# One load of tile numbers instead of two tables in the edge pass of a graph layer, and a group's offset behind the message product

## The chip, the cores and the metric

The kernel runs on one core of one Trainium2 chip. The metric is the time of one execution on the device in microseconds (us). The core's engines are TensorE (PE in the profile), VectorE (DVE), ScalarE (ACT), GpSimd (POOL) and SyncE (SP). Each has its own stream of instructions, worked off in order by its sequencer; an engine waits for another by semaphores.

## What is computed

A layer on 6250 nodes with 256 channels, and 200000 edges sorted by their target: a graph attention of 8 heads with an edge term, added to a linear-attention block and its feed-forward part, and then a feed-forward part with 8 experts of which each node takes one. The change is in the graph attention:

```python
h = (x @ W.T).reshape(n, H, D)
alpha = jnp.einsum('ehd,hd->eh', h[src], a_src) + jnp.einsum('ehd,hd->eh', h[dst], a_dst)
enc = jax.nn.relu(edge_attr @ edge_W.T + edge_b).reshape(-1, H, D)
alpha = alpha + jnp.sum(enc * h[dst], axis=-1)
alpha = jnp.where(alpha >= 0, alpha, 0.2 * alpha)
amax = jax.ops.segment_max(alpha, dst, num_segments=n)
ex = jnp.exp(alpha - amax[dst])
denom = jax.ops.segment_sum(ex, dst, num_segments=n)
attn = ex / jnp.maximum(denom[dst], 1e-10)
out = jax.ops.segment_sum(h[src] * attn[..., None], dst, num_segments=n)
```

## The kernel before

The edges are cut into segments of 512 (391 used), the nodes into 50 tiles of 125. An item is one segment beside one tile that it touches. Since the edges are sorted by target, going from an item to the next is a step either of the segment or of the tile, so there are 391 + 49 = 440 items, and item n has segment s and tile t with n = s + t. Two rows of a table in SBUF, `items`, hold s and t of every item (row 0 and row 1, 456 numbers each); row 2 holds step numbers for POOL.

The edge pass is one software pipeline that is written out for all 440 items plus 16 steps of run-out. In step k each engine does a part of several items, in a fixed order; `stepped`, which PE raises once a step behind the matmul of L1036, starts the step on the others. Items are handled in groups of four (G = EB = 4), and the softmax over a group (running maximum, exponent, offset) is spread over steps 6 to 15 after the group's first item.

- ScalarE, in step k: `e_relu` (enc, two activations, L763), in some steps a group's activation (L787, L791, L797, L798, L803), `keep_asrc` of item k-1 (L768, L769: it waits for the gathered rows, `rows_in`), `m_dt` of item k-12 (L773, writes dtile), `m_oneh` of item k-13 (four activations dist, L780, and one, oneh, L783, which waits for dist), `load_item` of item k+3 (L747, L749: three DMAs, issued from ScalarE's queue) and `next_tile` (L752 to L757: one more DMA where the tile changes, 49 times).
- PE: the tile's rows to the edges (L1046), the sum of messages (`m_sum`, L1105), the sum over a head (L1068), the group's small matmuls (L1080 to L1098) and the next item's edge term (L1036).
- VectorE: `m_acc` (adds bank 6 to the tile's sum, L1561), `g_scale` (L1547, first item of a group), `e_prod` (prod, L1475), the group's scans, `e_onehot` (L1468), and `m_msg` (the message product, L1553, of item k-14). The offset of a group is made by `g_delta` (L1535, ahead of the message product) and `g_delta2` (L1539, behind it), both in the step of the group's first message product; both messages and offset wait for `ex_kept`, which ScalarE raises at L798.
- POOL gathers the source rows, four indirect DMAs per segment (L530), into a ring of 16 segments; SP loads indices, penalties and links.

Segment and tile numbers are brought into an engine's registers by `item_regs` (L361 to L366), which loads consecutive numbers of a row of `items`; such a load is a TENSOR_LOAD at L364 in the profile. Once a group, ScalarE loads at the end of a step with k mod 4 = 3: segments of items k+4 to k+7 (`s_next`), tiles of items k+3 to k+7 (`t_next`, five), segments and tiles of items k-11 to k-8 (`s_dt`, `t_dt`). VectorE loads at the start of a step with k mod 4 = 0: tiles from item k+1 (`t_hot`), segments from item k-14 (`s_msg`), tiles from item k-16 (`t_acc`). PE loads tiles from item k+1 at the end of a step with k mod 4 = 3.

Of the kernel before, what the change touches and what calls it, by code (L numbers as in the profile page):

```python
# [36 lines left out]
NS = NCH // 4  # L37
# [75 lines left out]
def build_program(nc, io):  # L113
    stack = ExitStack()
    with stack:
# [40 lines left out]
        idx = [sb(f"idx{q}", [128, 4 * G], I32, gather_mem) for q in range(NI)]  # L156
        ring = al[:, RING_AT:RING_END].rearrange("p (j w) -> p j w", w=HR)

        def slot(m):
# [443 lines left out]
        def _(act):  # L603
# [162 lines left out]
            def keep_asrc(n, s):  # L766
                i = n % G
                act.wait_ge(rows_in, (s & 511) + 1)  # L768
                act.activation(apad[(n // G) % 2].rearrange("p (c i h) -> p c i h", c=4, i=G)[:, :, i, :], slot_of(s)[:, :, 0:H], ACT.Copy).then_inc(asrc_kept, 1)  # L769

            def m_dt(n, s, t):
                wait(act, dist_ready, n - NDT + 1)
                act.activation(dtile[n % NDT][:, :], dst_f[:, ds(4 * s, 4)], ACT.Identity, bias=tbase[:, ds(t, 1)]).then_inc(dt_ready, 1)  # L773
# [38 lines left out]
            load_tile(0)  # L812
            s0, t0 = item_regs(act, 0, 0, EB), item_regs(act, 1, 0, EB)
            for b in range(EB):
                load_item(b, s0[b])
                if b > 0:
                    next_tile(t0[b], t0[b - 1])
            act.wait_ge(wb_in, 16 * 12)
            s_kept = [s0[3]] + list(s0[0:3])
            s_next, t_next = item_regs(act, 0, EB - 1, EB), item_regs(act, 1, EB - 2, EB + 1)  # L820
            for k in range(STEPS):
# [9 lines left out]
                if 0 <= k - 1 < ITEMS:  # L831
                    keep_asrc(k - 1, s_kept[k % G])
                if 0 <= k - 12 < ITEMS:
                    m_dt(k - 12, s_dt[k % G], t_dt[k % G])
                if 0 <= k - 13 < ITEMS:
                    m_oneh(k - 13)
                if 0 < k < ITEMS - EB + 1:
                    b = k % EB
                    load_item((b - 1) % EB, s_next[b])
                    next_tile(t_next[b + 1], t_next[b])  # L840
                if k % EB == EB - 1:
                    s_kept = s_next
                if k % EB == EB - 1 and k + 1 < ITEMS:
                    s_next, t_next = item_regs(act, 0, k + EB, EB), item_regs(act, 1, k - 1 + EB, EB + 1)
                if k % G == G - 1 and 0 <= k - 11 < ITEMS:
                    s_dt, t_dt = item_regs(act, 0, k - 11), item_regs(act, 1, k - 11)
                if (g := group_at(k, 11)) is not None:
# [368 lines left out]
        def _(v):  # L1216
# [351 lines left out]
            for k in range(STEPS):  # L1568
                if k % G == 0:
                    if k + 1 < ITEMS:  # L1570
                        t_hot = item_regs(v, 1, k + 1, G)
                    if k + G > LM and k - LM < ITEMS:
                        m0 = max(0, k - LM)
                        s_msg = item_regs(v, 0, m0)
                    if k + G > LM + 2:
                        n0 = max(0, k - LM - 2)
                        t_acc = item_regs(v, 1, n0)
                g1, g2, g3, g4 = (group_at(k, lag) for lag in (6, 9, 11, 13))
# [29 lines left out]
                if g3 is not None:  # L1608
                    g_dif(g3, known)
                if g4 is not None:  # L1610
                    known = g_delta(g4)
                if 0 <= k - LM < ITEMS:
                    m_msg(k - LM, s_msg[k - LM - m0])
                if g4 is not None:
                    g_delta2(g4, known)
# [221 lines left out]
```

## Time and profile before

| | us |
|---|---|
| median of 3 runs | 4068.19 |
| lowest and highest | 4063.52, 4070.09 |
| the profiled execution | 4068.03 |
| its span in the profile | 4066.2 |
| PE busy | 3426.5 (84%) |
| VectorE busy | 2549.2 (63%) |
| ScalarE busy | 2030.5 (50%) |
| POOL busy | 1886.5 (46%) |
| ScalarE idle before L791 | 422.7 |

The edge pass lies between about 870 and 3310 us of the span. Register, branch, semaphore and DMA-issuing instructions aren't counted as busy; in the chain of work they stand under the engine's name with a q behind it.

### The profile page before, as it was taken

The numbers are of one execution on the slowest core, as the hardware profiler recorded it, in microseconds if no ns is written. First come the engines' busy times: TensorE is split into PE (matmuls) and PEld (weight loads), VectorE is DVE, ScalarE is ACT, GpSimd is POOL, SyncE is SP. The second block draws the span as 40 slices with busy tenths as digits, with TensorE's granted clock in tenths as the row PEclk, the third lists the DMA queues.
The fourth block names the chain that finished last, engine by engine and source line by source line (L and its number), as shares of the span: only waits on it lengthen the run. The fifth ranks groups of instructions, "written<-read, shape, count | busy, mean of one in ns | idle before, by whom it ended". The sixth has DMA issues, their size and how long they took to land.

```text
span 4066.2 us, 89355 instructions
## 1 busy us (share of the span) xinstructions
PE 3426.5 (84%) x22056; PEld 2364.3 (58%) x22057; DVE 2549.2 (63%) x6060; ACT 2030.5 (50%) x5653; POOL 1886.5 (46%) x1932
## 2 busy tenths in 40 slices
PE   4788899968888888888888888888888869909999
PEld 2447788844555555555555555555555548808888
DVE  4757665547777777777777777777777754411121
ACT  2312233326666666666666666666666644403332
POOL 3402000036777777777677666666666601051111
PEclk7899999979999999999999999999999989959999
DMA  4631011135555555555555555555545430021110
GB/s 150 207 127 49 24 36 32 35 78 123 132 132 133 139 136 137 138 136 136 135 137 135 127 134 130 131 131 127 129 128 129 123 127 28 25 70 32 38 36 25
DMA packets 331479, 422.49 MB, mean 104 GB/s; under 512 B 156282, under 2 KB 260475, under 8 KB 329624
## 3 DMA queue, kind: packets, MB, share of 16 engines
q0 software_dynamic: 86352, 241.03, 24.1%
q10 hardware_dynamic: 108338, 124.27, 10.1%
q1 hardware_dynamic: 136327, 51.97, 5.3%
q8 instruction: 174, 2.85, 0.3%
q14 instruction: 288, 2.36, 0.2%
HBM read 362.74 MB, written 55.13 MB: 103 GB/s over the span
## 4 chain that ended last, share of the span: by engine, by line
PE 32%; ACTq 21%; ACT 20%; issue 14%; POOL 4%; DMA 4%; DVE 4%; SPq 1%; DVEq 0%; POOLq 0%
ACT dist L780 10%; ACTq L749 7%; ACTq L364 7%; PE bank L1197 5%; PE bank L1209 5%; PE bank L1011 4%; PE bank L1156 4%; PE bank L1020 4%; ACT enc L763 4%; ACTq L747 3%; POOL al L530 2%; PE bank L1105 2%; ACT dtile L773 2%; POOL routed L583 1%; PE bank L923 1%
## 5 line engine op out<-in xcount | busy, mean ns | idle before, releaser
L530 POOL DMA_INDIRECT al<-h_tab,idx x1568 | 1652.4, 1054 | 918.3 <-issue 587.1
L763 ACT ACTIVATE enc<-bank,eb 128x512 f32<-128x512 f32 x880 | 554.0, 681 | 286.3 <-DVE prod L1475 125.2
L1046 PE MATMUL bank<-oneh_t,hbt 125*128 125x512 bf16 x2640 | 663.7, 389 | 25.4 <-issue 9.5
L1105 PE MATMUL bank<-msg,oneh 128*125 128x264 f32 x2352 | 583.9, 391 | 69.8 <-DVE r L1561 67.4
L1475 DVE SCALAR_TENSOR_TENSOR prod<-enc,adst,bank 128x512 f32<-128x512 f32 x880 | 629.1, 734 | 12.6 <-PE bank L1036 12.5
L1105 PEld LDWEIGHTS bank<-msg,oneh 128*125 128x125 f32 x2352 | 437.0, 189 | 204.9 <-issue 105.6
L780 ACT ACTIVATE dist<-iota_n,dtile 128x125 f32<-128x125 f32 x1760 | 553.6, 392 | 0.5 <-PE bank L1105 0.5
L1046 PEld LDWEIGHTS bank<-oneh_t,hbt 125*128 x2640 | 235.9, 99 | 341.9 <-issue 150.8
L1068 PE MATMUL bank<-prod,hsel 128*32 128x128 f32 x7040 | 285.0, 279 | 125.6 <-issue 123.5
L1553 DVE TENSOR_TENSOR msg<-al 128x1056 f32<-128x1056 f32 x294 | 367.0, 1248 | 11.8 <-issue 4.6
L1068 PEld LDWEIGHTS bank<-prod,hsel 128*32 128x32 f32 x7040 | 170.7, 109 | 287.2 <-issue 281.9
L1561 DVE TENSOR_TENSOR r<-r,bank 125x264 f32 x440 | 187.8, 427 | 213.7 <-PE bank L1036 190.7
L1105 PE MATMUL bank<-al,oneh 128*125 128x264 f32 x1168 | 291.2, 391 | 31.9 <-DVE r L1561 31.9
L783 ACT ACTIVATE oneh<-dist 128x500 f32<-128x500 f32 x440 | 272.9, 620 | 13.9
L1105 PEld LDWEIGHTS bank<-al,oneh 128*125 128x125 f32 x1168 | 217.0, 189 | 100.6 <-issue 50.3
L1036 PE MATMUL bank<-att,ew_bf 24*128 24x512 bf16 x880 | 194.5, 385 | 72.7 <-ACT enc L763 43.9
L791 ACT ACTIVATE al<-al 128x128 f32<-128x128 f32 x110 | 34.1, 310 | 422.9 <-issue 422.7
L884 ACT ACTIVATE al<-bank,b1f 128x256 f32<-128x256 f32 x224 | 106.0, 473 | 270.5 <-PE bank L1197 270.5
L542 POOL MEMSET al<- 128x2 f32 (+1 forms) x3 | 0.3, 112 | 516.5 <-DMA accd<-al 516.4
L1197 PE MATMUL bank<-al,w1f 128*128 128x256 f32 x896 | 200.5, 382 | 0.7 <-ACT al L878 0.7
L1020 PE MATMUL bank<-r 128*125 128x256 f32 x800 | 200.2, 379 | 0.0
L1011 PE MATMUL bank<-r 128*128 128x250 f32 x800 | 198.3, 377 | 0.0
(256 smaller groups left out, 5097.4 us busy)
## 6 DMA issues: line engine op xcount, KB each, us to landing
dstb<-dst ACTq DMA_DIRECT2D x440, 125.0 KB
al<-pen_d SPq DMA_DIRECT2D x1760, 4.0 KB
al<-h_tab,idx POOLq DMA_INDIRECT x1568
att<-attrx ACTq DMA_DIRECT2D x880, 24.0 KB
link<-links SPq DMA_DIRECT2D x880, 0.2 KB
attrx<-al ACTq DMA_DIRECT2D x8, 1176.0 KB, 12.3
hsplit<-hb POOLq DMA_DIRECT2D x25, 375.0 KB, 4.9
hbt<-hsplit ACTq DMA_DIRECT2D x50, 187.5 KB
```

The lines of the kernel that those rows point to most:

```text
L364: return nc.values_load_multi_w_load_instructions(items[0:1, ds(which * ITP + first, count)], engines=[eng.engine], min_val=low, max_val=t ...
L530: pool.indirect_dma_start(slot(m)[:, c, :], None, h_tab, bass.IndirectOffsetOnAxis(ap=idx[g % NI][:, k:k + 1], axis=0)).then_inc(gathered[ ...
L763: m = act.activation(enc[n % 2][:, k, :], bank[k][:, :], ACT.Relu, bias=eb[:, k:k + 1])
L780: m = act.activation(dist[q][:, c, :], iota_n[:, :], ACT.Abs, bias=dtile[n % NDT][:, c:c + 1], scale=-1.0)
L1011: m = pe.matmul(bank[FB3[j % 4]][:, 0:W2T], w1m[:, k, j * 128:(j + 1) * 128], ynT[:, k, :], start=(k == 0), stop=(k == KC - 1))
L1020: m = pe.matmul(bank[3 + u][0:P, 0:C], f1[:, j, u * P:(u + 1) * P], w2m[:, j, :], start=(j == 0), stop=(j == JF - 1))
L1046: pe.matmul(bank[2 + 2 * q + k][:, :], hbt[:, ds(t & (HT - 1), 1), a, k * 128:(k + 1) * 128].rearrange("p t c -> p (t c)"), oneh_t[q][:, : ...
L1068: pe.matmul(bank[7][32 * c:32 * c + 32, 0:128], hsel[:, i, :], prod[n % 2][:, k, c * 128:(c + 1) * 128], start=(i == 0 and k == 0), stop=F ...
L1105: m = pe.matmul(bank[6][0:P, 0:HO], oneh[n % NM][:, c, :], msg[n % NM][:, c, :], start=(c == 0), stop=(c == 3))
L1197: m = pe.matmul(bank[FB[j % 4]][:, 0:256], w1f[:, k, j * 128:(j + 1) * 128], xdT[:, k, :], start=(k == 0), stop=(k == KC - 1))
L1475: m = v.scalar_tensor_tensor(prod[q][:, k, :], enc[q][:, k, :], adst[:, k:k + 1], bank[2 + 2 * q + k][:, :], ALU.add, ALU.mult)
L1553: v.tensor_tensor(msg[n % NM][:, :, :].rearrange("p c (h e) -> p c h e", h=H), slot_of(s)[:, :, 8:HR].rearrange("p c (h e) -> p c h e", h= ...
```

## The change

`segment(n, t)` gives item n's segment as (n - t) & 511. ScalarE no longer loads `s0`, `s_next` and `s_dt`, VectorE no longer `s_msg`; they compute the segment from the item's number and the tile number that they have in a register. VectorE's `t_acc` becomes six numbers instead of four, so that it also holds the tiles of the items of `m_msg`. And `g_delta` moves behind `m_msg`.

```diff
+        def segment(n, t):
+
+            return nc.s_assert_within((n - t) & 511, 0, NS - 1, skip_runtime_bounds_check_because="an item is a step of one segment or of one tile")
...
             def keep_asrc(n, s):
                 i = n % G
-                act.wait_ge(rows_in, (s & 511) + 1)
+                act.wait_ge(rows_in, s + 1)
...
-            s_kept = [s0[3]] + list(s0[0:3])
-            s_next, t_next = item_regs(act, 0, EB - 1, EB), item_regs(act, 1, EB - 2, EB + 1)
+            t_kept = [t0[0], t0[0]] + list(t0[0:3])
+            t_next = item_regs(act, 1, EB - 2, EB + 1)
...
                 if 0 <= k - 1 < ITEMS:
-                    keep_asrc(k - 1, s_kept[k % G])
+                    keep_asrc(k - 1, segment(k - 1, t_kept[k % EB + 1]))
                 if 0 <= k - 12 < ITEMS:
-                    m_dt(k - 12, s_dt[k % G], t_dt[k % G])
+                    m_dt(k - 12, segment(k - 12, t_dt[k % G]), t_dt[k % G])
...
                     b = k % EB
-                    load_item((b - 1) % EB, s_next[b])
+                    load_item((b - 1) % EB, segment(k + EB - 1, t_next[b + 1]))
                     next_tile(t_next[b + 1], t_next[b])
...
                 if k % EB == EB - 1 and k + 1 < ITEMS:
-                    s_next, t_next = item_regs(act, 0, k + EB, EB), item_regs(act, 1, k - 1 + EB, EB + 1)
+                    t_next = item_regs(act, 1, k - 1 + EB, EB + 1)
                 if k % G == G - 1 and 0 <= k - 11 < ITEMS:
-                    s_dt, t_dt = item_regs(act, 0, k - 11), item_regs(act, 1, k - 11)
+                    t_dt = item_regs(act, 1, k - 11)
...
                         t_hot = item_regs(v, 1, k + 1, G)
-                    if k + G > LM and k - LM < ITEMS:
-                        m0 = max(0, k - LM)
-                        s_msg = item_regs(v, 0, m0)
-                    if k + G > LM + 2:
+                    if k + G > LM:
                         n0 = max(0, k - LM - 2)
-                        t_acc = item_regs(v, 1, n0)
+                        t_acc = item_regs(v, 1, n0, G + 2)
...
+                if 0 <= k - LM < ITEMS:
+                    m_msg(k - LM, segment(k - LM, t_acc[k - LM - n0]))
                 if g4 is not None:
                     known = g_delta(g4)
-                if 0 <= k - LM < ITEMS:
-                    m_msg(k - LM, s_msg[k - LM - m0])
-                if g4 is not None:
                     g_delta2(g4, known)
```

In the built program the new lines are register instructions on the engine's sequencer: for each item a move of the item's number, a subtract and an and. Moves into a register aren't printed in the order. On ScalarE, around the loads at the end of a group, before:

```order
L783 ACTIVATE oneh<-dist 128x500
L747 ISA
L747 DMA dstb<-dst 125x512
...
L364 TENSOR_LOAD items x4
L791 ACTIVATE al<-al 128x128
L763 ACTIVATE enc<-bank,eb 128x512 x2
L768 REGISTER_ALU x2
L769 REGISTER_ALU x2
L769 ISA
L769 ACTIVATE al<-al 128x4x8
L773 ISA
L773 ACTIVATE dtile<-dst_f,tbase 128x4
```

and after (all lines below L157 have moved by four):

```order
L787 ACTIVATE oneh<-dist 128x500
L751 REGISTER_ALU x2
L751 ISA
L751 DMA dstb<-dst 125x512
...
L368 TENSOR_LOAD items x2
L795 ACTIVATE al<-al 128x128
L767 ACTIVATE enc<-bank,eb 128x512 x2
L772 REGISTER_ALU
L773 REGISTER_ALU x2
L773 ISA
L773 ACTIVATE al<-al 128x4x8
L777 REGISTER_ALU x2
L777 ISA
L777 ACTIVATE dtile<-dst_f,tbase 128x4
```

Two loads of four are gone; the subtract and the and stand ahead of the item's DMAs and of dtile, and keep_asrc, which takes the segment that load_item made for the same item, has one instruction less.

On VectorE, in the step of a group's first message product (fin, L1515, then the offset dl and the product into a third buffer in al), before:

```order
L1515 TENSOR_TENSOR fin<-tot,link 1x8x4x4
L1535 TENSOR_TENSOR dl<-fin,top 1x8
L1553 REGISTER_ALU x2
L1553 ISA
L1553 TENSOR_TENSOR al<-al 128x1056
L1539 TENSOR_SCALAR dl<-dl 1x8
```

and after:

```order
L1519 TENSOR_TENSOR fin<-tot,link 1x8x4x4
L1557 REGISTER_ALU x4
L1557 ISA
L1557 TENSOR_TENSOR al<-al 128x1056
L1539 TENSOR_TENSOR dl<-fin,top 1x8
L1543 TENSOR_SCALAR dl<-dl 1x8
```

The first part of the offset has moved behind the product, and the product has two register instructions more ahead of it, besides the move.

## Rows read from the trace of the kernel before

**Rows 1.** The page, part 1: busy us, share of the span, instructions.

```profile
PE 3426.5 (84%) x22056; PEld 2364.3 (58%) x22057; DVE 2549.2 (63%) x6060; ACT 2030.5 (50%) x5653; POOL 1886.5 (46%) x1932
```

**Rows 2.** Busy time by stretch: length, PE, PEld, DVE, ACT, POOL, clock, DMA, GB/s.

```profile
930.00:1500.00 570.00, 487.45 (x3573) 295.65 (x3574) 419.38 (x885) 356.30 (x1038) 406.18 (x382) 0.97 0.54 132
1500.00:3250.00 1750.00, 1531.01 (x11480) 936.09 (x11478) 1346.68 (x2832) 1131.27 (x3315) 1176.86 (x1119) 1.00 0.53 132
```

**Rows 3.** Chain of work by line, 1500 to 3250 us.

```profile
by line: ACT dist L780 20.0%; issue 19.5%; ACTq L749 13.7%; ACTq L364 13.0%; ACT enc L763 7.9%; ACTq L747 6.2%; ACT dtile L773 3.2%; ACT al L769 2.1%; ACTq L769 2.1%; ACTq L768 1.1%; POOL al L530 1.0%; ACTq L752 1.0%; PE bank L1105 1.0%; PE
```

**Rows 4.** Chain of work by line, 930 to 1500 us.

```profile
by line: issue 22.6%; POOL al L530 13.3%; ACT dist L780 10.9%; ACTq L364 9.0%; ACTq L749 7.3%; DMA al<-h_tab,idx 6.3%; ACT enc L763 4.6%; PE bank L1105 4.6%; PE bank L1046 3.5%; ACTq L747 3.3%; ACT dtile L773 1.6%; ACTq L769 1.3%; PE bank L
```

**Rows 5.** Chain in order of time, one group's loads: start us, us, what.

```profile
2005.90 1.10 ACTq L364
...
2007.03 1.13 ACTq L364
...
2008.19 0.31 ACTq L364
...
2008.53 0.31 ACTq L364
...
2008.88 0.04 ACT al L791
```

**Rows 6.** Line L364, 2024 to 2030 us: ns min/median/max, first and last start.

```profile
L364 DVEq TENSOR_LOAD <-items x3: 349/958/967, 2025.0 to 2027.0; - x3
L364 ACTq TENSOR_LOAD <-items x3: 308/1102/1132, 2027.5 to 2029.8; - x3
L364 PEldq TENSOR_LOAD <-items x1: 335/335/335, 2025.0 to 2025.0; - x1
```

**Rows 7.** Line L364 at the end of the pass, 3262 to 3290 us.

```profile
L364 ACTq TENSOR_LOAD <-items x4: 308/308/310, 3274.3 to 3287.7; - x4
```

**Rows 8.** Chain in order of time: register instructions of next_tile on ScalarE's sequencer.

```profile
2013.41 0.04 ACTq L757
...
2013.47 0.04 ACTq L757
...
2013.55 0.04 ACTq L752
...
2013.62 0.06 ACTq L752
...
2013.71 0.03 ACTq L752
...
2013.78 0.29 ACTq L752
```

**Rows 9.** The same chain earlier in the step: L773's register instruction, second enc, dtile.

```profile
2009.41 0.06 ACTq L773
...
2009.67 0.68 ACT enc L763
...
2010.46 0.18 ACT dtile L773
```

**Rows 10.** Waits of ScalarE, 930 to 1500 us: total, times, longest.

```profile
ACT al L791 <- issue: 97.8, 25, 4.5
...
ACT al L769 <- POOLq L518: 23.4, 12, 3.8
```

**Rows 11.** Waits of ScalarE, 1500 to 3250 us.

```profile
ACT al L791 <- issue: 324.7, 81, 5.3
```

**Rows 12.** Waits of PE, 1500 to 3250 us.

```profile
PE bank L1105 <- DVE r L1561: 80.8, 80, 1.6
```

**Rows 13.** Waits of POOL, 930 to 1500 us.

```profile
POOL al L530 <- issue: 108.3, 329, 1.9
POOL al L530 <- PE bank L1036: 34.8, 27, 12.2
```

**Rows 14.** Waits of POOL, 1500 to 3250 us.

```profile
POOL al L530 <- PE bank L1036: 226.8, 109, 7.4
```

More of the change, by code:

```diff
@@ L812, in _ @@
             load_tile(0)
-            s0, t0 = item_regs(act, 0, 0, EB), item_regs(act, 1, 0, EB)
+            t0 = item_regs(act, 1, 0, EB)
             for b in range(EB):
-                load_item(b, s0[b])
+                load_item(b, segment(b, t0[b]))
                 if b > 0:
@@ L838, in _ @@
                     b = k % EB
-                    load_item((b - 1) % EB, s_next[b])
+                    load_item((b - 1) % EB, segment(k + EB - 1, t_next[b + 1]))
                     next_tile(t_next[b + 1], t_next[b])
                 if k % EB == EB - 1:
-                    s_kept = s_next
+                    t_kept = t_next
                 if k % EB == EB - 1 and k + 1 < ITEMS:
-                    s_next, t_next = item_regs(act, 0, k + EB, EB), item_regs(act, 1, k - 1 + EB, EB + 1)
+                    t_next = item_regs(act, 1, k - 1 + EB, EB + 1)
                 if k % G == G - 1 and 0 <= k - 11 < ITEMS:
-                    s_dt, t_dt = item_regs(act, 0, k - 11), item_regs(act, 1, k - 11)
+                    t_dt = item_regs(act, 1, k - 11)
                 if (g := group_at(k, 11)) is not None:
```

## The prediction, made before the result was known

> **What bounds the kernel now.** I read the page first, then the busy time by stretch, then the chain of work for each stretch, then single instructions in that chain. The page gives PE 3426.5 us busy of a span of 4066.2 and ScalarE only 2030.5 [rows 1], so by shares alone PE looks like the bound. But the change touches only the edge pass, which takes the span from about 870 us to 3310 us, and there the chain says otherwise. In its late part, 1500 to 3250 us, the longest entries of the chain are ScalarE's activations (dist 20.0%, enc 7.9%) and, with a q behind the engine's name, instructions that ScalarE's sequencer works off itself: DMA issues (L749 13.7%, L747 6.2%) and register loads from the items table (L364 13.0%) [rows 3]. PE's matmuls of L1105 have 1.0% there. PE is busy 1531 of 1750 us and ScalarE 1131 [rows 2]: what is full is ScalarE's in-order stream, engine and sequencer together. In the early part, 930 to 1500 us, the chain is mixed: POOL's gathers have 13.3%, L364 9.0%, L749 7.3% [rows 4].
>
> One group is four steps. Its loads stand at the end of the fourth: four of them in a row take 1.10, 1.13, 0.31 and 0.31 us, from 2005.90 until the next activation at 2008.88 [rows 5]. The next group's first load starts at 2027.5 [rows 6], so a group lasts 21.6 us, of which 2.9 are loads.
>
> **What a load costs.** In the program the four are, in order, s_next (4 numbers from index k+4, k being 3 mod 4), t_next (5 numbers from k+3), s_dt and t_dt (4 numbers from k-11, a multiple of four). The cheap ones start at a multiple of four, the dear ones don't. VectorE shows the same: its three (t_hot from k+1, s_msg from k-14, t_acc from k-16, k now a multiple of four) spread over 349, 958 and 967 ns, and PE's, which starts at a multiple of four, takes 335 ns [rows 6]. The other reading would be that the first two of any cluster are dear by their place. The end of the pass speaks against it: there only s_dt and t_dt are left, two by two, and all four loads take 308 to 310 ns [rows 7]. So I price by content: what goes away on ScalarE is 1.10 + 0.31 us and two gaps of 0.03 (the rest between the starts in [rows 5]), 1.47 us a group; what stays is t_next at 1.13 and t_dt at 0.31.
>
> The Trainium skill ("Runtime: NRT & Kernel Launch", section "Instruction fetch mechanics") puts such a register load at about 200 ns a register. The rows disagree: four registers cost 0.31 us or 1.10 us, never 0.8. By the page the eight registers that go would save 1.6 us a group, by the rows 1.47; over some 106 groups the sum would move by 14 us.
>
> **What is added on ScalarE.** An item's segment is now three register instructions: a move of the item's number (which the order doesn't print), a subtract, an and. They stand in load_item and in m_dt; keep_asrc uses the result that load_item made for the same item and loses one and. Their price is the distance from one start to the next: 0.06 us for a register operation followed by another (2013.41 to 2013.47), 0.07 for the last before the fused one (2013.55 to 2013.62), 0.07 for a move (2013.71 to 2013.78) [rows 8]. Three cost 0.19 to 0.20 us; I take 0.19.
>
> In load_item they are on the path: ScalarE's sequencer begins it when the oneh activation has been let go, all of its DMAs are waited out there, and only then comes the next step's enc. So +0.19 us on each of 436 steps, 0.76 a group. In m_dt they are covered: the sequencer reached L773 at 2009.41, while the engine was still in the two enc activations; dtile started at 2010.46 [rows 9]. That leaves about 0.9 us of cover after the 0.06 of the instruction, against 0.13 added (three more, one fewer ahead). Where ScalarE waits in keep_asrc for the gathered rows, the cover is gone: 12 times for POOL, 23.4 us [rows 10]. I allow 0.13 each, 2 us.
>
> Dropping the two loads doesn't uncover another wait at that place, as far as the rows tell: the engine's idle time before L791, the first activation after the loads, is 324.7 us at 81 places, 4.0 us each, and all of it is put down to issue, none to VectorE's x_dif or to PE [rows 11].
>
> **The sum.** Late part: 81 groups (the 81 of L791). Of the loads, 13.0% of 1750 = 227 us are on the chain, against 81 x 2.85 = 231 in all, 98%. Saved 81 x 1.47 x 0.98 = 117 us; added 324 steps x 0.19 x 0.98 = 60. Net 57. Early part: 25 groups [rows 10]; 9.0% of 570 = 51 us on the chain of 25 x 2.85 = 71, 72%. Saved 25 x 1.47 x 0.72 = 26; added 100 x 0.19 at 57% = 11 (of L749, which has two issues a step, the early chain holds 42 us or 0.21 an issue, the late one 240 us or 0.37). Net 15. There POOL is close: 406 us busy and 108 us of its own issue gaps in 570, and only 35 us of waiting for PE's steps [rows 2, 13], so I give back half of it, 8 us. Less the 2 us of above: 57 + 15 - 8 - 2 = 62 us. The first groups and the last ones add nothing that counts.
>
> **VectorE.** It loses s_msg (0.96 us) and has t_acc of six numbers instead of four. Six numbers from a multiple of four stand in no row: the nearest are 0.35 us (four from such a place) and 1.13 us (five from another); I take the dear end, as six reach past a block of four just as the dear ones do. Then VectorE saves 0.96 + 0.35 - 1.13 = 0.2 us a group, at the cheap end 1.0. Each message product has three register instructions more, that run ahead under the engine's work except in the group's first, where they stand behind the wait for ex_kept: there the product comes some 0.2 us later, and the offset (L1535, L1539) behind it, 0.15 us each with the wait between them. PE asks for the offset one step later, and ScalarE's g_keep one group later. All of this I cost at nothing, because ScalarE's stream hides it: PE waits 80.8 us for VectorE's L1561 at 80 places [rows 12], one a group, and the late chain names L1561 nowhere among its larger entries [rows 3]. If VectorE were the one that ends last, the cheap load would be worth 1.0 us less a group and the dear one, with 0.4 for the product and the offset, 0.2 more: over 106 groups 106 us faster or 21 slower. As it isn't on the chain, I keep a little of that for the range only.
>
> SP, POOL and PE have the same instructions as before. PE is idle for 219 us of the late 1750 [rows 2], 2.7 us a group; taking 0.7 a group from it leaves it short of full. POOL's late waits for steps are 226.8 us [rows 14], 2.8 a group.
>
> The Trainium skill ("Perfetto Trace Analysis", "Sequencer-only Instruction") says that only the execution of such an instruction is in the profile, not the hand-over after it. The trace agrees: 0.03 to 0.04 us are shown where 0.06 pass. Priced by the shown durations the three would cost 0.11, and the gain would be 30 us more; I price by the distance.
>
> The profiled execution took 4068.03 us, 0.16 under the median of 4068.19, so 4068 - 62 = **4006 us**, 1.5% less.
>
> **The rivals.**
> - *Another engine takes over part of it.* A gather costs POOL 406 / 382 = 1.06 us and 108.3 / 329 = 0.33 of gap [rows 2, 13], 22 us for the 16 of a group without a change of tile, and after the change a group would last 20.9. Late, there are 1119 / 81 = 13.8 gathers a group, 19.2 us, and a ring of 16 segments evens out neighbouring groups. If POOL, or the exchange between PE and VectorE, ends last in every second group, half of the gain stays: 4068 - 31 = 4037. For it: POOL's 13.3% of the early chain; against: its late waits, 2.8 us a group.
> - *The first loads are dear by place (slower).* Place: the end of the group's fourth step. Only the cheap two would be saved, 0.31 + 0.31 + 0.06 = 0.68 us, against 0.76 added. It decides as soon as what is saved in a group falls under the 0.76. Late 81 x (0.76 - 0.68) x 0.98 = 6 us more; early 25 x 0.68 x 0.72 = 12 saved against 11 added; and the 2 us behind waits: +7, so 4075. Against it: [rows 7].
> - *The cover in m_dt is thinner than it looks.* 0.13 us on each of 440 steps is 57 us: 4006 + 57 = 4063, within 0.2% of before. Against it: 0.9 us of cover in [rows 9].
> - *It doesn't do what it says.* In the order the loads of a group go from four to two on ScalarE, and three to two on VectorE, so this has no chance worth naming.
>
> **How the numbers follow.** Forecast 0.73; another engine 0.15; thin cover 0.05; dear by place 0.04; 0.03 for something not seen here, most of it slower. The forecast's own bounds: register operations at two thirds of their distance (a third of the 71 us added is 24) and nothing given back to POOL, 4006 - 24 - 8 = 3974; all of the early saving lost and a few us late, 4020. The range takes in the first rival: 3974 to 4038 us. What this kernel's measurement can tell from no change is about 0.2%, 8 us. The second rival, slower by 7, lies at that edge and is split. Faster by more: 0.73 + 0.15 = 0.88; within it: 0.05 + 0.02 = 0.07; slower by more: 0.02 + 0.03 = 0.05.
>
> **What would show it.** In the profile after: two loads at the group's end on ScalarE, about 1.1 and 0.31 us, and a group of 20.9 us late in the pass; L364's successor at 6 to 7% of the late chain; between oneh and the dstb issue 0.19 us more than now; dtile still starting 0.12 us behind the kept activation; VectorE's second load at about 1.0 us. The prediction is wrong if both remaining loads cost 1.1, if POOL's gathers are in the late chain with more than a few per cent, or if dtile starts late behind its register instructions.

## The result and the profile after

| | us |
|---|---|
| predicted | 4006 (3974 to 4038) |
| measured, median of 9 runs | 4027.99 (4023.68 to 4036.53) |
| before, median of 10 runs | 4067.96 (4060.74 to 4076.79) |
| ratio | 0.9905 (95% interval 0.9894 to 0.9916) |
| the profiled execution, its span | 4031.25, 4029.4 |

The change makes the kernel 0.95% faster, 40 us by the medians. The forecast was 62. The time lies in the range, and the gain is two thirds of what was forecast. It lies beyond the forecast's own bounds, 3974 to 4020; the range holds it because it took in the first rival.

Late in the pass the chain is still ScalarE's, with half of the loads that it had ([rows 3] before), here for 1500 to 3250 us:

```profile
by line: issue 23.4%; ACT dist L784 16.7%; ACTq L753 11.3%; ACTq L751 7.0%; ACTq L368 6.1%; PE bank L1109 4.6%; POOL al L534 4.4%; ACT dtile L777 2.6%; ACT al L773 2.5%; ACTq L777 2.3%; PE bank L1050 2.2%; ACT enc L767 2.2%; ACTq L773 1.7%;
```

Early, from 930 to 1500 us ([rows 4] before), it is mostly not ScalarE's any more: POOL's gathers have gone from 13.3% to 18.9% and PE's L1109 from 4.6% to 10.9%, and dist is down from 10.9% to 4.9%.

```profile
by line: issue 22.4%; POOL al L534 18.9%; PE bank L1109 10.9%; PE bank L1050 7.9%; ACT dist L784 4.9%; DMA al<-h_tab,idx 4.0%; PE bank L1072 3.9%; ACTq L368 3.5%; ACTq L753 3.1%; PE bank L1040 2.8%; ACT enc L767 2.0%; ACTq L751 1.8%; PE ban
```

The busy time by stretch (length, PE, PEld, DVE, ACT, POOL, clock, DMA, GB/s) gives the pace. A group has 41 activations on ScalarE (nine a step and five for the group), so a group lasts 41 times the stretch divided by the count behind ACT. The kernel before has its early stretch in [rows 2]; its late one, here up to 3100 us, is this:

```profile
1500.00:3100.00 1600.00, 1400.78 (x10510) 856.55 (x10509) 1232.13 (x2592) 1035.59 (x3035) 1080.43 (x1028) 1.00 0.54 133
```

The kernel after, both stretches:

```profile
930.00:1500.00 570.00, 495.69 (x3598) 299.52 (x3589) 427.95 (x890) 362.86 (x1045) 420.92 (x387) 0.96 0.55 133
1500.00:3100.00 1600.00, 1430.49 (x10750) 874.92 (x10749) 1275.28 (x2646) 1058.59 (x3102) 1156.49 (x1051) 0.99 0.56 135
```

Late, a group went from 1600 x 41 / 3035 = 21.61 us to 1600 x 41 / 3102 = 21.15, 0.46 less, 37 us over 81 groups. Early it went from 570 x 41 / 1038 = 22.51 to 22.36, 0.15 less, 4 us over 25. Forecast were 57 and 7. The early stretch starts at a fixed time, and the pass doesn't start at the same time in every execution. Counted by items, from the oneh of item 0 to that of item 120 (30 groups), the early part went from 674.4 us to 667.0, 7 less.

Where the 0.46 come from is seen in ScalarE's own stream. First the chain in order of time around one group's loads (start us, us, what), the rows that answer to [rows 5], from the kernel after:

```profile
2017.55 1.34 ACTq L368
...
2018.91 0.32 ACTq L368
...
2019.28 0.04 ACT al L795
```

From the first load to the activation behind the loads it was 2008.88 - 2005.90 = 2.98 us, and it is 2019.28 - 2017.55 = 1.73: 1.25 less, where 1.47 were forecast. The load of t_next took 1.13 us as the second of the cluster and takes 1.34 as its head (1.31 in the median of the late part). Next, from oneh to the item's first DMA, in the kernel after:

```profile
2022.23 0.04 ACT oneh L787
...
2022.30 0.05 ACTq L751
...
2022.37 0.04 ACTq L751
...
2022.43 0.04 ACTq L751
...
2022.51 0.03 ACTq L751
...
2022.57 0.51 ACTq L751
```

The subtract and the and stand at 2022.30 and 2022.37; the instructions of 2022.43 and 2022.51 were there before. The move stands ahead of them, under the start of oneh, where the chain doesn't show it. From oneh to the DMA it is 0.34 us; in the kernel before the same two entries stand at

```profile
2011.83 0.05 ACT oneh L783
...
2011.97 0.52 ACTq L747
```

0.14 us apart. So 0.20 a step, 0.80 a group, against 0.76 forecast. 1.25 - 0.80 = 0.45 us is the group's gain late. The cover in m_dt held: the last register instruction of L777 starts at 2019.95, and dtile at 2020.86, with 0.9 us between. (The chain counts dtile from the end of the activation ahead. In the timeline it starts at 2020.75, 0.12 behind the start of that one, as the prediction said.)

```profile
2019.95 0.06 ACTq L777
...
2020.86 0.18 ACT dtile L777
```

### The profile page after: what moved, and what is told of

Read it like the earlier page. It is cut to its first block, busy times and chain, and to the rows that moved or that the text cites. A ratio compares the mean times of both kernels' runs of the same rounds, so it can differ in the third digit from the quotient of the medians.

```text
span 4029.4 us, 92546 instructions
## 1 busy us (share of the span) xinstructions
PE 3436.5 (85%) x22056; PEld 2371.5 (59%) x22057; DVE 2576.5 (64%) x6060; ACT 2035.6 (51%) x5653; POOL 1949.7 (48%) x1932
## 4 chain that ended last, share of the span: by engine, by line
PE 38%; ACTq 16%; issue 15%; ACT 14%; POOL 6%; DVE 5%; DMA 3%; SPq 1%; DVEq 1%; POOLq 0%
ACT dist L784 8%; ACTq L753 5%; PE bank L1201 5%; PE bank L1213 5%; POOL al L534 5%; PE bank L1015 4%; PE bank L1160 4%; PE bank L1024 4%; PE bank L1109 4%; ACTq L751 3%; ACTq L368 3%; PE bank L1050 2%; PE bank L927 1%; POOL routed L587 1%; ACT enc L767 1%
## 5 line engine op out<-in xcount | busy, mean ns | idle before, releaser
L534 POOL DMA_INDIRECT al<-h_tab,idx x1568 | 1715.6, 1094 | 815.2 <-issue 605.7
L1109 PE MATMUL bank<-msg,oneh 128*125 128x264 f32 x2352 | 589.6, 394 | 49.9 <-DVE r L1565 46.5
L1109 PEld LDWEIGHTS bank<-msg,oneh 128*125 128x125 f32 x2352 | 440.4, 191 | 191.6 <-issue 87.4
L1557 DVE TENSOR_TENSOR msg<-al 128x1056 f32<-128x1056 f32 x294 | 368.9, 1255 | 13.3 <-issue 3.5
L1109 PE MATMUL bank<-al,oneh 128*125 128x264 f32 x1168 | 290.3, 390 | 24.0 <-DVE r L1565 23.6
L1109 PEld LDWEIGHTS bank<-al,oneh 128*125 128x125 f32 x1168 | 215.9, 188 | 93.4 <-issue 42.9
L1213 PE MATMUL bank<-al 128*128 x896 | 198.0, 379 | 0.0
```

What stands on the lines that cost most here:

```text
L534: pool.indirect_dma_start(slot(m)[:, c, :], None, h_tab, bass.IndirectOffsetOnAxis(ap=idx[g % NI][:, k:k + 1], axis=0)).then_inc(gathered[ ...
L1109: m = pe.matmul(bank[6][0:P, 0:HO], oneh[n % NM][:, c, :], msg[n % NM][:, c, :], start=(c == 0), stop=(c == 3))
L1213: m = pe.matmul(bank[3 + u][:, 0:C], hT[:, j, u * 128:(u + 1) * 128], wd[:, ds(e[u], 1), j * C:(j + 1) * C].rearrange("p e c -> p (e c)"), ...
L1557: v.tensor_tensor(msg[n % NM][:, :, :].rearrange("p c (h e) -> p c h e", h=H), slot_of(s)[:, :, 8:HR].rearrange("p c (h e) -> p c h e", h= ...
```

## The experiments

Theory A is that of the prediction: late, ScalarE's stream ends last and VectorE's half is covered, and early POOL takes part of the gain. Against it stood, first, theory B, that VectorE's longer register sequences or the late offset had taken the missing 20 us, and theory C, that VectorE's cheaper loads had brought part of the gain. All ratios are against runs of the kernel before on the same chip, whose medians were 4063.81 us beside the first four experiments, 4063.32 beside the next four and 4064.88 beside the last four. The groups' lengths, early and late, are worked out as above, each from one profiled execution.

| run | us | ratio (interval) | early group | late group |
|---|---|---|---|---|
| before | 4067.96 | | 22.51 | 21.61 |
| the change | 4027.99 | 0.9905 (0.9894 to 0.9916) | 22.36 | 21.15 |
| ScalarE's half | 4020.27 | 0.9888 (0.9871 to 0.9905) | 21.90 | 21.19 |
| VectorE's half | 4084.19 | 1.0046 (1.0028 to 1.0064) | 22.93 | 21.63 |
| offset alone | 4069.07 | 1.0012 (1.0003 to 1.0021) | 22.89 | 21.55 |
| loads swapped | 4028.37 | 0.9910 (0.9894 to 0.9927) | 22.34 | 21.20 |
| before, three gathers | 4038.93 | 0.9945 (0.9930 to 0.9960) | 21.25 | 21.59 |
| the change, three gathers | 3989.35 | 0.9817 (0.9801 to 0.9832) | 20.98 | 21.12 |
| VectorE's half, three gathers | 4040.68 | 0.9946 (0.9931 to 0.9961) | 21.48 | 21.61 |
| load of eight | 3984.11 | 0.9804 (0.9788 to 0.9820) | 22.21 | 20.75 |
| loads of four, ScalarE | 3952.90 | 0.9723 (0.9706 to 0.9740) | 22.01 | 20.37 |
| loads of four, both | 3952.87 | 0.9728 (0.9710 to 0.9747) | 22.13 | 20.35 |
| load_item early | 3911.84 | 0.9618 (0.9600 to 0.9637) | 21.60 | 19.93 |
| early and fours | 3922.61 | 0.9658 (0.9636 to 0.9680) | 21.60 | 20.15 |

**The parts of the change alone.** ScalarE's half, with VectorE's lines as before:

```diff
...
-                    if k + G > LM:
+                    if k + G > LM and k - LM < ITEMS:
+                        m0 = max(0, k - LM)
+                        s_msg = item_regs(v, 0, m0)
+                    if k + G > LM + 2:
                         n0 = max(0, k - LM - 2)
-                        t_acc = item_regs(v, 1, n0, G + 2)
+                        t_acc = item_regs(v, 1, n0)
...
-                if 0 <= k - LM < ITEMS:
-                    m_msg(k - LM, segment(k - LM, t_acc[k - LM - n0]))
                 if g4 is not None:
                     known = g_delta(g4)
+                if 0 <= k - LM < ITEMS:
+                    m_msg(k - LM, s_msg[k - LM - m0])
...
```

> ScalarE computes its segments as in the changed kernel; VectorE keeps its three loads and the offset ahead of the product, as before. Theory A (ScalarE's in-order stream ends last, VectorE's part is covered): 4028 us within 4, as the whole change. Theory B (VectorE's longer register sequences and the late offset took back the missing 20 us): 4005 to 4015. Theory C (VectorE's cheaper loads brought part of the gain): 4035 or more.

It took 4020.27 us, against the 4005 to 4015 of theory B and the 4028 within 4 of theory A: between the two. The whole change's median is 8 us higher, and so is that of the swapped loads below, which ran on the same chip and are the whole change but for their order: 4021.84 to 4034.72 in six runs, against 4013.39 to 4022.72 in five. VectorE's half on the kernel before:

```diff
...
-                    if k + G > LM and k - LM < ITEMS:
-                        m0 = max(0, k - LM)
-                        s_msg = item_regs(v, 0, m0)
-                    if k + G > LM + 2:
+                    if k + G > LM:
                         n0 = max(0, k - LM - 2)
-                        t_acc = item_regs(v, 1, n0)
+                        t_acc = item_regs(v, 1, n0, G + 2)
...
-                    m_msg(k - LM, s_msg[k - LM - m0])
+                    m_msg(k - LM, segment(k - LM, t_acc[k - LM - n0]))
```

> VectorE computes the segment of the message product from the tile number (two loads a group, the second of six numbers), ScalarE and the offset as before. Theory A: 4068 us within 4. Theory B: 4075 to 4090. Theory C: 4055 to 4062. In all of them the second load takes about 0.81 us, as in the changed kernel.

It is slower by 0.46%. Theory A's "4068 us within 4" has failed for it, and the 4075 to 4090 of theory B hold. And the offset:

```diff
-                if g4 is not None:
-                    known = g_delta(g4)
                 if 0 <= k - LM < ITEMS:
                     m_msg(k - LM, s_msg[k - LM - m0])
                 if g4 is not None:
+                    known = g_delta(g4)
                     g_delta2(g4, known)
```

> Only the group's offset goes behind the message product on VectorE. Theory A: 4068 us within 4. Theory B: 4075 or more, since L1561 comes 0.2 to 0.4 us later once a group.

1.0012 with an interval that leaves out 1: a loss of some 5 us, under what was named for theory B and at the limit of what can be told. So VectorE's part does cost. But where? Not late: the table's late groups are 21.61, 21.63 and 21.55 us. There VectorE's part is covered, as theory A says. Early, the table has 22.93 and 22.89 against 22.51, but its stretch starts at 930 us, and the pass started 4 and 3 us later in these two executions (its first enc at 884.9 and 884.0 instead of 880.7). Counting by items shows what is left of that. For the kernel before and for VectorE's half, the oneh of items 0 and 120 are these:

```profile
933.50 0.62 ACT L783 ACTIVATE oneh<-dist 128x500 f32<-128x500 f32 x1
1607.91 0.62 ACT L783 ACTIVATE oneh<-dist 128x500 f32<-128x500 f32 x1
```

```profile
937.24 0.62 ACT L787 ACTIVATE oneh<-dist 128x500 f32<-128x500 f32 x1
1622.35 0.62 ACT L787 ACTIVATE oneh<-dist 128x500 f32<-128x500 f32 x1
```

| run | oneh of item 0 | of item 120 | 30 groups, us |
|---|---|---|---|
| before | 933.5 | 1607.9 | 674.4 |
| the change | 935.7 | 1602.8 | 667.0 |
| ScalarE's half | 930.0 | 1582.2 | 652.3 |
| VectorE's half | 937.2 | 1622.4 | 685.1 |
| offset alone | 939.4 | 1616.3 | 676.9 |
| before, three gathers | 935.3 | 1577.5 | 642.2 |
| the change, three gathers | 936.3 | 1564.9 | 628.6 |
| VectorE's half, three gathers | 933.0 | 1579.8 | 646.8 |

So VectorE's half costs 11 us in the early part and the offset alone 2 or 3, and it has 3 more between the first enc and item 0's oneh (55.4 us instead of 52.8). These are single executions, and those of one kernel lie up to 20 us apart; the medians carry the sizes, and the places are read from here. The parts don't add up: alone they cost 19 and 5 us by the ratios, and together, beside ScalarE's half, 8.

The busy times of the run with VectorE's half show the two stretches:

```profile
930.00:1500.00 570.00, 488.97 (x3518) 294.75 (x3517) 414.81 (x868) 352.47 (x1019) 419.25 (x376) 0.95 0.52 129
1500.00:3100.00 1600.00, 1406.99 (x10495) 857.55 (x10494) 1239.51 (x2589) 1035.81 (x3033) 1160.08 (x1031) 0.99 0.53 133
```

Early, POOL's 376 gathers take 419.25 us, 1.12 us each, against 406.18 / 382 = 1.06 before. That led to theory P: early, POOL's gathers end last, and VectorE's half costs because it changes how long a gather takes. For the offset alone it is less likely: POOL has 10.0% of that run's early chain, where it had 13.3% before.

**What a load costs.** ScalarE's two loads in the other order:

```diff
-                if k % EB == EB - 1 and k + 1 < ITEMS:
-                    t_next = item_regs(act, 1, k - 1 + EB, EB + 1)
                 if k % G == G - 1 and 0 <= k - 11 < ITEMS:
                     t_dt = item_regs(act, 1, k - 11)
+                if k % EB == EB - 1 and k + 1 < ITEMS:
+                    t_next = item_regs(act, 1, k - 1 + EB, EB + 1)
```

> The changed kernel with ScalarE's two loads in the other order, t_dt (four numbers) ahead of t_next (five). If a dear load costs 0.18 us less when it stands behind another (1.31 us alone at the head, 1.13 us as the second before the change): t_next 1.13, t_dt 0.31, a group 0.18 us shorter, 4028 - 16 = 4012 us. If the five numbers cost 1.31 wherever they stand and the place brings nothing: 4028 us within 4, and a cluster of 1.7 us as now.

The time didn't move (4028.37), and yet the five numbers don't cost 1.31 wherever they stand. In the chain of that run:

```profile
2033.05 0.50 ACTq L368
...
2033.59 1.14 ACTq L368
```

The head is now t_dt, and it takes 0.50 us where it took 0.32; t_next is back at 1.14. So the first load of a cluster pays some 0.18 us whatever it is, and the change, which took away the cluster's first load, didn't take away that. Neither of the two expected answers was the whole one.

Then the place in the table, with a load of eight numbers from a multiple of four:

```diff
-                    t_next = item_regs(act, 1, k - 1 + EB, EB + 1)
+                    t_next = item_regs(act, 1, k + 1, 2 * EB)[2:2 + EB + 1]
```

> The changed kernel with ScalarE's t_next read as eight numbers from k+1, a multiple of four, instead of five from k+3. If numbers from a multiple of four come four at a time (0.31 us, and 0.18 more at the head of a cluster): the load takes 0.5 to 0.85 us instead of 1.31, a late group is 0.5 to 0.8 us shorter, 3970 to 3990 us. If the price goes by the number of registers, 0.2 us each and more: 1.9 us, a group 0.6 longer, 4090 us.

Three registers more, and a cheaper load (line L368, 2010 to 2035 us, ns min/median/max; t_dt is the 313, t_next the 823). That one is among the long ones; most are like those of the group at 2067 us:

```profile
L368 ACTq TENSOR_LOAD <-items x2: 313/568/823, 2026.1 to 2027.0; - x2
```

```profile
L368 ACTq TENSOR_LOAD <-items x2: 312/522/731, 2067.0 to 2067.7; - x2
```

3984.11 us, 44 less than the change. It is the place in the table that makes a load dear. The durations go as if numbers from a multiple of four came four at a time (0.31 us for four, 0.73 - 0.18 = 0.55 for eight) and others one at a time (1.10 - 0.18 = 0.92 for four, 1.13 for five). The late group fell by 0.40 us, less than the 0.5 to 0.8 expected: PE's L1109 now leads the late chain (14.8%), and dist has 6.0%.

**POOL early.** Three gathers instead of four take away a quarter of POOL's work. These kernels leave out the fourth quarter of each segment's rows, from the 17th segment on, so they don't compute the layer and serve for the timing alone:

```diff
-                for c in range(4):
+                for c in range(4 if m < RING else 3):
...
-                pool.wait_ge(gathered[m % NGS], 64 * (m // NGS) + 64)
+                pool.wait_ge(gathered[m % NGS], sum(64 if j < RING else 48 for j in range(m % NGS, m + 1, NGS)))
```

> The kernel before with three gathers instead of four for each segment from the 17th on; the fourth quarter of such a segment keeps the rows of an earlier one. It takes a quarter of POOL's gather work away and changes nothing else on the engines. Theory P (POOL's gathers end last in the first 600 us of the edge pass, where a group takes 22.6 us against 21.6 later): the early groups fall to 21.6, 30 groups by 1.0, about 4035 us. Theory Q (something between PE and VectorE holds the early groups): 4060 us or more.

4038.93 us: the early groups fall from 22.51 to 21.25, and the late ones stay at 21.59.

> The changed kernel with three gathers for each segment from the 17th on, as in the run beside it. Theory P: the change now gains in every group what it gains late, 0.49 us, 110 groups, 54 us: about 54 under that run, 3981 us. Theory Q: the distance stays at 38 us.

3989.35 us, 49.6 under the run beside it instead of 38 to 40, and 4 less than the 54 expected. Early and late groups are now alike, 20.98 and 21.12, as the busy times of that run show:

```profile
930.00:1500.00 570.00, 508.95 (x3853) 310.56 (x3853) 455.98 (x951) 382.61 (x1114) 340.71 (x313) 1.00 0.47 117
1500.00:3100.00 1600.00, 1423.44 (x10753) 870.44 (x10753) 1273.20 (x2652) 1060.18 (x3106) 860.15 (x785) 1.00 0.44 113
```

> VectorE's half of the change alone (19 us slower with four gathers), with three gathers for each segment from the 17th on. Theory P (VectorE's half costs only by lengthening POOL's gathers, 1.05 to 1.12 us each, where POOL ends last): same as the kernel before with three gathers, within 4 us. Theory Q (it costs by its own register instructions on the path): 12 us or more above that run.

4040.68 against 4038.93: the 19 us that VectorE's half costs with four gathers are gone, although its register instructions are all there. (By items the early part is 4.6 us longer in this execution than in that beside it, less than executions of one kernel differ.) The three runs fit theory P and refute theory Q. In the last of them the gathers weren't longer either (1024 ns in the mean, 1062 in the run beside it), so it doesn't show by itself that POOL would have covered longer ones. The offset was never tried with three gathers. (A fourth gather is also a quarter of the gathers' traffic, and 132 GB/s fall to 115 early; these runs don't part POOL's issue time from that.)

One rival stays open. TensorE's granted clock (the mean over the early stretch, as a share of 2.4 GHz) moves with the early groups: 0.97 before, 0.95 with VectorE's half and with the offset alone, 0.99 with ScalarE's half and 0.99 to 1.00 with three gathers. PE's matmuls in that stretch took 487.45 us / 3573 = 136 ns each before and 488.97 / 3518 = 139 with VectorE's half; at 141 matmuls a group these 3 ns are about as much as the loss. Whether the clock only follows from PE waiting longer for POOL, or makes part of the loss itself, no run here parts.

Why a gather gets longer can be read from the timelines. On the kernel after, VectorE's products and POOL's gathers (start us, us):

```profile
2026.91 1.26 DVE L1557 TENSOR_TENSOR msg<-al 128x1056 f32<-128x1056 f32 x1
...
2031.34 1.26 DVE L1557 TENSOR_TENSOR al<-al 128x1056 f32<-128x1056 f32 x1
```

```profile
2027.28 1.70 POOL L534 DMA_INDIRECT al<-h_tab,idx  x1 [0.30 <-DMA al<-h_tab,idx]
2029.29 0.95 POOL L534 DMA_INDIRECT al<-h_tab,idx  x1 [0.30 <-issue]
...
2031.84 1.57 POOL L534 DMA_INDIRECT al<-h_tab,idx  x1 [0.30 <-issue]
```

The gather of 2027.28 began under a product that ended at 2028.17, and ended at 2028.98, 0.81 us later; that of 2031.84 began under one that ended at 2032.60, and ended at 2033.41, again 0.81 us later. One that meets no product takes 0.95. The traces show this throughout: of the pass's gathers that start at least 0.2 us before a message product's end, 202 of 206 end 0.80 to 0.85 us behind that end in the kernel before, and 320 of 322 with VectorE's half. So such a gather waits for the product's end. How many do is a matter of where the products fall, and each part of the change moves them: 206 before, 180 with ScalarE's half, 222 with the offset alone, 322 with VectorE's half, 332 with the whole change. The gathers' mean over a whole run, by the page's group of costliest instructions (busy us, mean ns), before, for ScalarE's half and for VectorE's half:

```profile
L530 POOL DMA_INDIRECT al<-h_tab,idx x1568 | 1652.4, 1054 | 918.3 <-issue 587.1
```

```profile
L534 POOL DMA_INDIRECT al<-h_tab,idx x1568 | 1649.7, 1052 | 866.9 <-issue 611.4
```

```profile
L534 POOL DMA_INDIRECT al<-h_tab,idx x1568 | 1755.2, 1119 | 832.8 <-issue 611.0
```

and 1077 ns with the offset alone, 1094 with the whole change. Between kernels that differ in VectorE's lines alone, the mean and the time go the same way: 23 ns more and 5 us for the offset, 65 ns and 19 us for VectorE's half, 42 ns (1052 to 1094) and 8 us between ScalarE's half and the whole change. Across the others they don't, since ScalarE's own part shortens the early groups too. The Trainium skill ("SBUF — State Buffer", section "SBUF: two separate sides") says that VectorE and GpSimd share a pair of ports that one of them holds for a whole instruction, and that on VectorE an instruction with two inputs in SBUF contends for it, but only with a GpSimd instruction that reads SBUF. The product has two such inputs, and a gather's end that hangs on the product's end is what a lock of this kind would give. Whether the gather counts as one that reads SBUF, and so whether this is the reason, no run here shows.

**Toward a better kernel.** With the prices known, every tile number can be loaded in a block of four from a multiple of four, if a block is kept until the next group has used its last numbers:

```diff
-                    t_next = item_regs(act, 1, k - 1 + EB, EB + 1)
+                    t_block, t_new = t_new, item_regs(act, 1, k + 1 + EB, EB)
+                    t_next = list(t_block[2:4]) + list(t_new[0:3])
```

> ScalarE computes segments as in the changed kernel, and its tile numbers come in two loads of four from a multiple of four (each block is kept until the next group needs its last numbers); VectorE and the offset as before the change. By the prices so far the two loads take 0.49 + 0.31 us, 0.24 less than with the load of eight. If ScalarE still ended last, 3984 - 20 = 3964 us. Since with the load of eight PE's matmuls are already 15% of the late chain, I expect less: 3965 to 3980 us.

3952.90 us, 12 less than the lowest expected, though only part of the difference to the load of eight is the load's: the run also has VectorE's lines of before, which alone were worth 8. The two loads are 0.48 and 0.31 us:

```profile
L368 ACTq TENSOR_LOAD <-items x2: 310/396/482, 2027.7 to 2028.3; - x2
```

> The changed kernel with loads of four from a multiple of four on ScalarE and on VectorE. VectorE's two loads should take 0.35 us each, some 0.53 at the head, 0.9 less a group than now. If PE and VectorE end last once ScalarE is shorter, this is faster than the run with VectorE as before: 3950 to 3965 us. If POOL ends last, the two are within 5 us of each other.

Two loads of about 0.35 us on VectorE instead of 0.98 and 0.81 leave the time where it is, 3952.87: VectorE's own loads aren't what the others wait for. The expectation took such a result for a sign that POOL ends last, and that it isn't: in the late chain (1500 to 3200 us) ScalarE's dist still leads with 16.3%, and POOL's gathers have 5.6%. What remains then is the place of load_item in ScalarE's step. On the changed kernel:

```diff
                 if k < ITEMS:
                     e_relu(k)
+                if 0 < k < ITEMS - EB + 1:
+                    b = k % EB
+                    load_item((b - 1) % EB, segment(k + EB - 1, t_next[b + 1]))
+                    next_tile(t_next[b + 1], t_next[b])
                 if (g := group_at(k, 13)) is not None:
                     g_keep(g)
...
-                if 0 < k < ITEMS - EB + 1:
-                    b = k % EB
-                    load_item((b - 1) % EB, segment(k + EB - 1, t_next[b + 1]))
-                    next_tile(t_next[b + 1], t_next[b])
```

> The changed kernel with load_item and next_tile right behind e_relu in ScalarE's step instead of behind oneh. It tests that the three register instructions and the three DMA issues are paid because of their place: under the two enc activations 1.2 us of each step is covered, 4.8 a group on ScalarE's stream. Theory A: ScalarE no longer ends last, the group falls to what POOL and PE need, 20.2 to 20.6 us late, and the time to 3950 to 3985 us. Rival: the issue time counts wherever it stands: 4028 us.

3911.84 us, 0.9618 of before and the fastest of all: the three register instructions and the three DMA issues were paid because of their place. The gain is larger than the 3950 to 3985 expected; a part of that is that I took POOL's and PE's need at 20.2 us a group and the late group is 19.93. The late chain (1500 to 3200 us) has no line of ScalarE among its larger ones:

```profile
by line: POOL al L534 20.7%; issue 18.7%; PE bank L1109 17.1%; PE bank L1050 8.5%; PE bank L1072 4.9%; DMA al<-h_tab,idx 4.7%; PE bank L1040 3.0%; DVE r L1565 2.3%; DVEq L368 1.9%; DVE prod L1479 1.8%; DVE msg L1557 1.7%; PE bank L1075 1.2%
```

> Both on ScalarE (loads of four, load_item right behind e_relu), VectorE and the offset as before the change. If POOL and PE hold the pass by then, no more than the better of the two: 3945 to 3975 us, with POOL's gathers or PE's matmuls leading the late chain. If ScalarE were still last: under 3920 us.

3922.61 us, which is 22 under the 3945 to 3975 expected for a pass held by POOL and PE, whose lines do lead its late chain (POOL's gathers 19.4%, PE's sum of messages 15.3%, from 1500 to 3250 us). The price of that pass had been taken too high, as in the run before. It is 11 us above load_item early alone: with ScalarE off the chain its cheaper loads bring nothing. It differs from that run in VectorE's lines as well, and which of the two makes the 11 us wasn't tried.

## Why the prediction was right in its direction and its gain half as large again as measured

- **What bounds the kernel.** Right, and it carried the forecast: late, ScalarE's in-order stream ends last. Taking 0.58 us more from its load (the load of eight, 0.73 instead of 1.31) took 0.40 us from the late group, and moving its DMA issues 1.22. Of the signs that the prediction named, two loads are left, L364's successor has 6.1% of the late chain, and dtile starts as it said. Missed are the group of 20.9 us late (21.15), the load of about 1.1 us (1.34), VectorE's second load of about 1.0 (0.81), and POOL's gathers in the late chain, which went from 1.0% to 4.4%, at the edge of the few per cent that it had allowed.
- **What goes away on ScalarE: the term that was mis-sized.** The prediction took 1.10 + 0.31 us and two gaps, 1.47 a group, for the two loads. The rows show 1.25, since t_next, now the head of the cluster, costs 1.34 instead of 1.13; the swapped loads show that the head of ScalarE's cluster pays 0.18 us whichever it is. "I price by content" was half of the truth: the price has a part by content and a part by place. 81 x 0.22 = 18 us late by these rows, 81 x 0.18 = 15 by the medians, which is most of the difference there (57 against 37 us). The rival "dear by place" had been put as all or nothing, so that its small true part was in no bound.
- **The per-register price.** The Trainium skill's 200 ns a register ("Runtime: NRT & Kernel Launch", "Instruction fetch mechanics"), which [rows 5] seemed to refute, is near for numbers that don't start at a multiple of four: five took 1.13 us behind another load, 0.23 each, and four take 0.96 us on VectorE, 0.24 each. For aligned fours it is far off, 0.31 us or 0.08 each. The page states its figure for loads from HBM; the table here lies in SBUF.
- **What is added on ScalarE.** 0.19 a step forecast, 0.20 measured, on the path in load_item and covered in m_dt, as said.
- **POOL early.** Given back to POOL were 8 of 15 us, which leaves 7. Measured is a gain of 4 by the fixed stretch and of 7 by items, and with three gathers the early part gains 13.6 (642.2 to 628.6). So about half is lost where POOL has four gathers to make, as forecast. But ScalarE's half alone, with the same four gathers, gains 22 us there (674.4 to 652.3, in an execution 6 us under its median). What is lost comes with VectorE's lines, then, and not with a fixed need of POOL; that the size fits is luck in part.
- **VectorE's part: the step that failed.** "All of this I cost at nothing, because ScalarE's stream hides it" is right for the late part and wrong for the early one, where it costs 8 us in the change (4028 against 4020). POOL stood in the prediction as a fixed need of 1.06 us a gather. That VectorE's timing moves that length (1052 to 1094 ns) was not seen; whether all of the 8 us goes through it, or some through the clock, is open.
- **An error about the code.** The description and the prediction put the offset into the step of the group's first message product. It is a step earlier, beside the last product of the group before, whose ex_kept has long been raised. So the product didn't come 0.2 us later behind a wait, it came earlier: before, at 2015.66 to 2015.97, the offset and then the product stood behind ScalarE's L798; after, the product starts at 2026.91, right behind fin at 2026.47. The price of nothing for it, late, was right all the same.
- **t_acc with six numbers.** Taken at the dear end, 1.13 us; it takes 0.81 (0.35 for four and two single ones). It changes nothing.

```profile
L368 DVEq TENSOR_LOAD <-items x2: 811/906/1001, 2016.8 to 2017.8; - x2
```

- **The rival of another engine** at 4037 lies nearer to the 4028 than the forecast of 4006 does, and its mechanism is in part what happened. Of the 22 us that were missing, 15 to 18 are the head of the cluster, which no rival priced as it is, and VectorE's part early, 8 us, is about the rest. That the time lies in the range is owed to the rival's place in it.

## What to carry to other kernels

Where a sequencer's stream ends last, price what it does by the distance between starts, and look at where it stands: the same register instructions and DMA issues were on the chain behind a wait and left it when they stood under a long activation. Moving them (4028 to 3912 us) was worth three times what saving two loads had been (4068 to 4028). An instruction that follows others of its kind shows its price in that place only; what is left after an edit may cost more than it did. A stretch that starts at a fixed time also counts when the pass began; count a fixed number of items instead. And an engine that is near its limit must be priced with what its neighbours do to its instructions, not with its mean.

## What the runs showed of the hardware

- A load of registers from a table in SBUF costs by where it starts. From a multiple of four: four numbers 0.31 us on ScalarE and 0.35 on VectorE, eight 0.73 at the head of a cluster on ScalarE, six 0.81 on VectorE. From elsewhere: on ScalarE four 1.10 and five 1.31 to 1.34 at the head, five 1.13 behind another; on VectorE four 0.96. On ScalarE the head of a cluster pays 0.18 us; on VectorE two loads of the same kind, one behind the other, take 0.96 each.
- A gather of POOL that starts at least 0.2 us before the end of VectorE's message product ends 0.80 to 0.85 us after that end (202 of 206 in the kernel before, 328 of 332 in the kernel after), and takes up to 1.70 us instead of 0.95 in the rows above.
- A plain register instruction on ScalarE is shown with 0.03 to 0.05 us, and the next starts 0.06 to 0.07 after it.
